# The mixture of experts at the end of a two-layer decoder: routing to combination as one program, rows gathered by indirect DMA

**Profiler page.** The page is one execution under the profiler, slowest core; times in us unless marked ns, Lnnn a source line. Parts: engine busy times, 40 slices in busy tenths (PEclk is TensorE's granted clock), DMA queues, the critical chain, the costliest instruction groups (busy, mean ns, idle before and its releaser), DMA issues. The chain is left out here.

```text
span 1136.6 us, 15562 instructions
## 1 busy us (share of the span) xinstructions
PE 922.9 (81%) x4764; PEld 688.4 (61%) x4764; DVE 609.7 (54%) x1494; ACT 371.4 (33%) x863; POOL 314.1 (28%) x422
## 2 busy tenths in 40 slices
PE   7658999979978899999998995788785666989870
PEld 6434556567757787877785773456452554666650
DVE  5756899724436855566622544788854421222227
ACT  3415666713324323223310221444341102333313
POOL 8301222301111222122200113343411371434324
PEclk9968999979989999999998997898976787999985
DMA  6753332051000000000005900000001322333224
GB/s 239 222 145 98 93 89 55 2 214 70 1 1 1 1 1 1 1 1 0 0 1 231 225 1 0 1 1 1 1 1 74 121 98 70 94 89 93 85 97 148
DMA packets 47508, 75.68 MB, mean 67 GB/s; under 512 B 10832, under 2 KB 37840, under 8 KB 46544
## 3 DMA queue, kind: packets, MB, share of 16 engines
q1 hardware_dynamic: 42576, 64.17, 18.1%
q0 software_dynamic: 4864, 10.64, 2.7%
HBM read 49.46 MB, written 25.21 MB: 66 GB/s over the span
## 5 line engine op out<-in xcount | busy, mean ns | idle before, releaser
L1120 PE MATMUL ff_u<-XT,pack 128*128 128x256 f32 (+1 forms) x640 | 147.0, 383 | 16.1 <-DVE ff_hidden L1306 15.4
L1120 PEld LDWEIGHTS ff_u<-XT,pack 128*128 128x128 f32 x640 | 118.7, 190 | 40.7 <-DVE ff_hidden L1306 24.6
L683 DVE TENSOR_REDUCE at_neg_max<-at_row 128x2 f32<-128x512 f32 x128 | 84.6, 676 | 33.2 <-PE at_row L511 32.8
L238 POOL TENSOR_SCALAR n_spread<-n_moments 128x2 f32<-128x2 f32 x40 | 9.0, 224 | 297.1 <-DVE n_moments L212 296.9
L1179 ACT ACTIVATE ff_act<-ff_u 128x256 f32<-128x256 f32 (+1 forms) x80 | 33.8, 426 | 168.0 <-PE ff_u L1120 167.9
L629 ACT ACTIVATE at_probs<-at_col 128x512 f32<-128x512 f32 x128 | 69.5, 596 | 50.7 <-PE at_col L526 50.6
L1143 PE MATMUL ff_y<-pack,ff_hidden 128*128 128x256 f32 x368 | 81.1, 380 | 1.9 <-DVE ff_hidden L1313 1.9
L2323 PE MATMUL ex_u<-pack,ex_x_t 128*128 x192 | 67.9, 477 | 15.7 <-issue 14.4
L1143 PEld LDWEIGHTS ff_y<-pack,ff_hidden 128*128 128x128 f32 x368 | 69.2, 190 | 11.7 <-DVE ff_hidden L1313 2.7
L2281 POOL DMA_INDIRECT expert_out<-ex_y_sb,ex_going x48 | 47.0, 980 | 88.9 <-ACT ex_y_sb L2367 88.9
L1306 DVE TENSOR_TENSOR ff_hidden<-ff_act,ff_u 128x256 f32<-128x256 f32 x64 | 26.7, 417 | 75.7 <-ACT ff_act L1179 75.6
(11 more groups left out here) (307 smaller groups left out, 2002.5 us busy)
## 6 DMA issues: line engine op xcount, KB each, us to landing
pack<-in_pack SPq DMA_DIRECT2D x1, 6424.0 KB, 20.4
ex_rows<-sorted_rows SPq DMA_DIRECT2D x48, 128.5 KB, 2.1
sorted_rows<-zeros SPq DMA_DIRECT2D x1, 6144.0 KB, 39.1
pack<-in_pack SPq DMA_DIRECT2D x1, 4352.0 KB, 14.7
m_down<-in_pack SPq DMA_DIRECT2D x1, 4096.0 KB, 12.2
co_got<-expert_out SPq DMA_DIRECT2D x8, 512.0 KB, 3.9
parts_q<-ph_parts_q SPq DMA_DIRECT2D x8, 384.0 KB, 2.8
parts_k<-ph_parts_k SPq DMA_DIRECT2D x8, 384.0 KB, 3.6
```

The lines of the kernel that those rows point to most:

```text
L683: eng.tensor_reduce(neg_max[:, t, G * g + 2 * pair:G * g + 2 * pair + 2], bank_row[:, 2 * pair:2 * pair + 2, :], AX.X, ALU.max, negate=Tru ...
L1120: last = eng.matmul(bank_u[u % 2][:, w, :], weights[:, i, col:col + P], c.XT[:, bass.ds(i * B * S + S * b.n, S)], start=i == 0, stop=i == ...
```

**Timings so far.**

| what | before |
|---|---|
| time, median of 3 runs | 1140.75 us |
| the profiled execution: its own time, its span | 1139.16 us, 1136.6 us |
| TensorE matmul busy (PE) | 922.9 us, 81% |
| VectorE busy (DVE) | 609.7 us, 54% |
| ScalarE busy (ACT) | 371.4 us, 33% |
| GpSimd busy (POOL) | 314.1 us, 28% |
| granted TensorE clock, mean | 0.911 of full speed |
| TensorE busy and clock, 875 to 898 us (routing) | 9.18 of 23 us, 0.58 |
| the same, 898 to 945 us (rows sent, shared expert) | 29.87 of 47 us, 0.86 |
| the same, 945 to 1100 us (tiles) | 130.62 of 155 us, 0.95 |
| the same, 1100 to 1137 us (combination) | 10.18 of 37 us, 0.64 |

**Task.**

```python
def _L1_xattn_ref(x, cond, wq, bq, wkv, bkv, wp, bp):
    ...
    q = _qdq(x) @ _qdq(wq).T + bq
    ...
    attn = jax.nn.softmax(jnp.einsum('bnhd,bmhd->bhnm', q, k) * scale, axis=-1)
    o = jnp.einsum('bhnm,bmhd->bnhd', attn, v).reshape(B, N, C)
    out = _qdq(o) @ _qdq(wp).T + bp

def _L1_ffn_ref(x, gate_w, w_gate, w_up, w_down, sw_gate, sw_up, sw_down, expert_bias):
    ...
    logits = flat @ gate_w.T
    probs = jax.nn.softmax(logits, axis=-1)
    biased = logits + expert_bias
    _, top_idx = jax.lax.top_k(biased, K)
    top_w = jnp.take_along_axis(probs, top_idx, axis=-1)
    top_w = top_w / jnp.sum(top_w, axis=-1, keepdims=True)
    combine = jnp.sum(jax.nn.one_hot(top_idx, E, dtype=flat.dtype) * top_w[..., None], axis=1)
    out = jnp.zeros_like(flat)
    for e in range(E):
        out = out + combine[:, e:e + 1] * _swiglu(flat, w_gate[e], w_up[e], w_down[e])
    out = out + _swiglu(flat, sw_gate, sw_up, sw_down)
...
x = _layernorm(x + _L0_xattn_ref(...))
...
x = _layernorm(x + _L1_xattn_ref(...))
x = _layernorm(x + _L1_ffn_ref(...))
```

**Modification.** Routing, shared expert, tiles and combination become one block. Each token's row is stored twice by plain DMAs to a tensor `rows` while rounded attention runs. VectorE builds one-hot matrices of every pair's tile and lane, and 32 bf16 products on TensorE turn them into the source row of each place in a tile; GpSimd gathers a tile's rows by an indirect DMA, and its stores stay. All eight batches of the shared expert come before the tiles; ScalarE copies their banks and GpSimd multiplies and adds. TensorE loads one expert's number at a time, behind the first product of the tile before. `expert_out` is laid out by expert choice before token, so that the fetches of the combination move pieces of 1 KB instead of 2 KB. The clearing of `sorted_rows` goes. In rounded attention the tiles of tokens are turned into another bank and the products come in another order; in the first cross attention GpSimd copies the context's keys beside the tokens' and one product makes both scores.

```diff
+                def gather_keys(b):
+
+                    if b.past(2):
+                        eng.wait_ge(pe_scores, b.back(2).count(2, 2))
+                    eng.tensor_copy(keys[b.par][:, :, S:KEYS], c.x0_g[:, :, CTX * b.n:CTX * (b.n + 1)]).then_inc(pool_keys, 1)
+                laps(eng, [(gather_keys, (0,)), (norm.pool(eng), (2,))], B)
...
+        c.rows_kept = c.sem("rows_kept")
+        kept_rows = c.d_rows.rearrange("(t k p) d -> p t k d", p=P, k=KE)
+
         with nc.Block() as block:
+            @block.sync
+            def _(eng):
+                def keep_rows(b):
+                    eng.wait_ge(norm.pool_scale, b.count(norm.POOL_PER, norm.KEPT))
+                    for k in range(KE):
+                        eng.dma_start(kept_rows[:, 2 * b.n:2 * b.n + 2, k, :], rows_of(b)).then_inc(c.rows_kept, 16)
+                laps(eng, [(keep_rows, (0,))], B)
...
                 def turn_x(a):
                     eng.wait_ge(pool_round, a.count(2, 2))
-                    if a.past(1):
-                        eng.wait_ge(act_x, a.back(1).count(1, 1))
-                    if a.past(2):
-                        eng.wait_ge(dve_rows, a.back(2).count(1, 1))
-                    turn_tiles(c, eng, bank_a, x_round[a.par]).then_inc(pe_x, 1)
-
-                def project_q(a):
-                    eng.wait_ge(act_x, a.count(1, 1))
                     if a.past(1):
                         eng.wait_ge(act_q, a.back(1).count(1, 1))
                     if a.past(4):
                         eng.wait_ge(act_logits, a.back(4).count(1, 1))
+                    turn_tiles(c, eng, bank_q, x_round[a.par]).then_inc(pe_x, 1)
+
+                def project_q(a):
+                    eng.wait_ge(act_x, a.count(1, 1))
                     for j in range(DC):
                         for i in range(DC):
                             last = eng.matmul(bank_q[:, j, :], weight[0][:, i, j * P:(j + 1) * P], x_t[:, i, :],
...
+                def turn_o(z):
+                    eng.wait_ge(act_o, z.count(1, 1))
+                    if z.past(1):
+                        eng.wait_ge(dve_rows, z.back(1).count(1, 1))
                     turn_tiles(c, eng, bank_a, o_t).then_inc(pe_rows, 1)
...
                     if b:
                         turn_probs(b, 0)
                     if y:
@@ -1741,25 +1746,23 @@
                     if b:
                         turn_probs(b, 2)
                         turn_probs(b, 3)
-                    if z:
-                        turn_rounded(z)
                     if a:
                         score(a, 0)
                         score(a, 1)
                     if z:
-                        out(z)
+                        turn_rounded(z)
                     if a:
                         score(a, 2)
-                    if b:
-                        pv(b)
+                    if z:
+                        out(z)
                     if y:
                         router_logits(a, y)
                     if a:
                         score(a, 3)
                     if b:
-                        turn_o(a, b)
-
-                eng.wait_ge(c.in_mixture, 48)
+                        pv(b)
+
+                eng.wait_ge(c.in_mixture, 16)
...
+                eng.tensor_scalar(tile[:, :], place[:, :], 1 / P, 0.5 / P - 0.5, ALU.mult, ALU.add).then_inc(dve_route, chain.one())
+                eng.wait_ge(dve_route, chain.so_far())
+                eng.tensor_scalar(tile[:, :], tile[:, :], ROUND, None, ALU.add).then_inc(dve_route, chain.one())
+                eng.wait_ge(dve_route, chain.so_far())
+                eng.tensor_scalar(tile[:, :], tile[:, :], ROUND, None, ALU.subtract).then_inc(dve_route, chain.one())
+                eng.wait_ge(dve_route, chain.so_far())
+                eng.scalar_tensor_tensor(lane[:, :], tile[:, :], float(-P), place[:, :], ALU.mult, ALU.add).then_inc(dve_route, chain.one())
+                eng.wait_ge(dve_route, chain.so_far())
+                for n in range(CHUNKS):
+                    at = slice(n * CHUNK, (n + 1) * CHUNK)
+                    lanes, tiles = [P, CHUNK, P], [P, CHUNK, MTILES]
+                    eng.tensor_tensor(tile_hot[:, at, :], c.iota[:, 0:MTILES].unsqueeze(1).broadcast_to(tiles),
+                                      tile[:, at].unsqueeze(2).broadcast_to(tiles), ALU.is_equal).then_inc(dve_route, chain.one())
+                    eng.tensor_tensor(lane_hot[:, at, :], c.iota[:, 0:P].unsqueeze(1).broadcast_to(lanes),
+                                      lane[:, at].unsqueeze(2).broadcast_to(lanes), ALU.is_equal).then_inc(dve_route, chain.one())
+                    eng.wait_ge(dve_route, chain.so_far())
+                    eng.tensor_tensor(tile_from[:, at, 0, :], tile_hot[:, at, :],
+                                      c.iota[:, 1 + n * CHUNK:1 + (n + 1) * CHUNK].unsqueeze(2).broadcast_to(tiles),
+                                      ALU.mult).then_inc(dve_route, chain.one())
+                    eng.tensor_scalar(tile_from[:, at, 1, :], tile_hot[:, at, :], c.lane_less, None, ALU.mult).then_inc(dve_route, chain.one())
+                    HOT[n] = chain.k
...
                 eng.tensor_scalar(c.tile_expert[:, :], expert[:, :], float(E - 1), None, ALU.min).then_inc(dve_route, chain.one())
-                eng.wait_ge(dve_route, chain.so_far())
+
+                eng.wait_ge(pe_route, INVERSE)
+                eng.tensor_copy(found[:, :, :], bank_i.rearrange("p (k n) -> p k n", k=2)).then_inc(dve_route, chain.one())
...
+
+                def inverse(n):
+                    eng.wait_ge(dve_route, HOT[n])
+                    for s in range(n * CHUNK, (n + 1) * CHUNK):
+                        last = eng.matmul(bank_i, lane_hot[:, s, :], tile_from[:, s, :, :].rearrange("p k n -> p (k n)"),
+                                          start=s == 0, stop=s == SLOTS_E - 1)
+                    if n == CHUNKS - 1:
+                        last.then_inc(pe_route, 1)
+
+                def share_up(b, k):
+                    if b:
+                        eng.wait_ge(s_act_u, 2 * (b - 1) + k + 1)
+                    for w in range(2):
+                        for i in range(DC):
+                            last = eng.matmul(bank_su[k][:, w, :], (c.s_gate, c.s_up)[w][:, i, k * P:(k + 1) * P],
+                                              c.XT[:, i * B * S + S * b:i * B * S + S * (b + 1)], start=i == 0, stop=i == DC - 1)
+                    last.then_inc(s_pe_u, 1)
+
+                def share_down(b):
+                    eng.wait_ge(s_pool_h, 2 * (b + 1))
+                    if b > 1:
+                        eng.wait_ge(s_act_y, b - 1)
+                    for t in range(2):
+                        for k in range(2):
+                            last = eng.matmul(bank_sy[b % 2][:, t, :], s_hidden[b % 2][:, k, t * P:(t + 1) * P],
+                                              c.s_down[:, k, :], start=k == 0, stop=k == 1)
+                    last.then_inc(s_pe_y, 1)
+
+                for b in range(B):
+                    share_up(b, 0)
+                    if b == 1:
+                        ranks()
+                    share_up(b, 1)
+                    if b:
+                        share_down(b - 1)
+                    if b == 4:
+                        for n in range(CHUNKS):
+                            inverse(n)
+                share_down(B - 1)
+
                 eng.wait_ge(dve_init, 2)
...
+                def load_expert(n):
+                    held[n] = eng.value_load(c.tile_expert[0:1, n:n + 1], min_val=0, max_val=E - 1)
 
...
                     last.then_inc(pe_u, 1)
+                    if n.low + 1 < MTILES:
+                        load_expert(n.low + 1)
...
+                def share_silu(b):
+                    for k in range(2):
+                        eng.wait_ge(s_pe_u, 2 * b + k + 1)
+                        if b:
+                            eng.wait_ge(s_pool_h, 2 * (b - 1) + k + 1)
+                        eng.activation(s_silu[k][:, :], bank_su[k][:, 0, :], ACT.Silu)
+                        eng.activation(s_up[k][:, :], bank_su[k][:, 1, :], ACT.Copy).then_inc(s_act_u, 1)
+
+                def share_y(b):
+                    eng.wait_ge(s_pe_y, b + 1)
+                    if b > 1:
+                        eng.wait_ge(s_pool_x, b - 1)
+                    eng.activation(s_y[b % 2][:, :, :], bank_sy[b % 2], ACT.Copy).then_inc(s_act_y, 1)
+
+                for b in range(B):
+                    share_silu(b)
+                    if b:
+                        share_y(b - 1)
+                share_y(B - 1)
+
                 def keep_x(n):
...
+                def share_hide(b):
+                    for k in range(2):
+                        eng.wait_ge(s_act_u, 2 * b + k + 1)
+                        if b > 1:
+                            eng.wait_ge(s_pe_y, b - 1)
```

(81 more changed lines are left out.)

445 lines of the change are left out of this document (134 added, 311 removed).

**Effect.** Run time went down by 4.8%.

The kernel after takes 1086.24 us, the median of four runs from 1084.01 to 1087.96 us, beside 1140.63 us for the kernel before in the same comparison. The ratio is 0.9523, with a 95% interval of 0.9504 to 0.9541: 4.8% faster, 12 us under the forecast of 1098 us. The profiled execution's span is 1082.2 us where that of before was 1136.6 us.

What follows compares the result with a forecast made beforehand. It took TensorE's work to bound the stretch before the tiles and the tiles, with GpSimd's 123 us under TensorE's 132 us. Terms of −12, −12, −8, −9 and −1 us sum to −42 us: 1098 us, range 1075 to 1122.

Steps and rivals of the forecast that it cites:

- the five places: Stretch before the tiles −12 us, tiles −12, end −8, rounded attention −9, context attention with row stores −1.
- Before the tiles: Routing to first tile: sending stores and barrier go, eight shared batches (44 us) come ahead; tiles start near 932, 12 us earlier.
- The tiles: Expert tiles, 146.2 us: one register load behind each product hides most of TensorE's 14.4 us "issue" idle, minus 12 us.
- TensorE's 132 us: In the tiles, GpSimd's 96 gathers and stores at 1.28 us, 123 us, were to stay under this TensorE time.
- The queueing that I had feared: Tiles: register load not hidden, GpSimd's gathers and stores queue; 4.0 us a tile instead of 2.75, 1158 us; slower 0.05.
- The end: Last store to first sum of the combination: no barrier or shared batches, about 5 of 13.3 us remain, minus 8 us.
- Rounded attention: The new order avoids TensorE's 19.2 us wait for rows that free a shared bank, VectorE close behind: minus 9 us.
- Context attention and the row stores: Context attention and the stores of rows, taken together: minus 1 us.

**Why the prediction was right, and where its sum was off.**

The kernel got 54.4 us faster by the profile (1136.6 to 1082.2 us; by the runs 1140.63 to 1086.24 us), where I had forecast 42 us, with 1098 us as the likeliest time and 1075 to 1122 us as the range. The direction and the five places were right; the terms were mis-sized, and one cost was missing. Three terms were too small (by 7.5, 7.8 and 3.4 us) and two too large (by 2.4 and 3.7 us), so the sum is nearer than its terms partly by luck.

**The main causes** are two, of 20 us each. GpSimd no longer sends rows one store after the other ahead of the tiles, and the shared expert starts together with routing: from routing to the first turned tile it takes 48.2 instead of 67.7 us. And TensorE no longer stands still for expert numbers: the tiles fell from 145.2 to 125.4 us. Runs show most of both. With half of the sending stores left out of the kernel before, the first of these stretches fell by 13.9 us, until the shared expert ended it. With the numbers of four tiles loaded at once again, in the new kernel, the tiles took 140.9 us, 15.5 us more, and the kernel 1100.93 us.

**Before the tiles: forecast −12 us, measured −19.5 us.** The step was that TensorE's own work would fill the stretch, and it does: 50.15 us busy of 50.2 us, and 10.1 us less with two of the eight shared batches left out. The size was wrong in its terms. I had put 59 us together from 44 us for eight shared batches, 9 us for the small products, 2 us of transposes and 4 us of low clock; from 875 us that gives 934 us, and I wrote 932. Batches follow one another every 5.2 us (41.4 us for eight), less than the sum of their two rows. The ranks took 0.27 and 1.80 us, the counts 0.55 us and the inverse 1.56 us, 4.2 us in all, and the transposes 1.9 us. The low clock cost about 3 us: the first 24 product records took 8.43 us, where the later pace of 3.62 us for 16 gives 5.43 us. Together that is 50.5 us.

**The tiles: forecast −12 us, measured −19.8 us.** I had read the 14.4 us of "issue" idle as the whole cost of the loads, less a rest. The products' starts tell more: every fourth came 4.08 us after the one before instead of 2.49 us, 1.6 us and not 1.2 us for each of twelve loads. The sequencer's records agree: 1.63 us from a load of four numbers to the instruction behind it, of which the load itself is 0.33 us and what follows for each number 0.29 us. Also the old stretch began cold: it had 9.9 us to the first store, at a granted clock of 0.61, against 6.8 us at 1.00.

I had held that GpSimd's gathers and stores, 123 us for all, stay under TensorE's 132 us. The 123 us were right, but the 132 us were TensorE's old time less the idle row. Without the waits TensorE needs 2.49 us a tile (120 us), and GpSimd's two indirect DMAs need 2.57 us, which is the distance of the stores over most of the stretch. So GpSimd now sets the pace there, by a little. The buffers carry the difference at first; twice near the end TensorE's products start 3.04 and 3.20 us apart, when ScalarE waits up to 2.33 us for a store to land. Over the whole stretch the products start 2.53 us apart on average, about 2 us in all above TensorE's own pace. The queueing that I had feared, 4.0 us a tile with GpSimd's gathers and stores behind each other, did not come.

**The end: forecast −8 us, measured −5.6 us.** The first sum came 7.9 us sooner after the last store, as worked out. 4.4 us of that lie before the first fetch (2.5 instead of 6.9 us after the store), where GpSimd's DRAIN at the end of the tiles' block, 3.97 us, had stood; the other 3.5 us lie between fetch and sum and were not tested. What my sum lacked is the DRAIN at the end of the new, single block: 8.21 us after 96 indirect DMAs, from 1073.76 to 1081.97 us, where the wait for the last output ended at 1077.33 us. It was 2.66 us after 32 and 3.97 us after 48 in the kernel before. Cut into three blocks, the new kernel has it between store and fetch instead (+6.6 us there, −4.4 us at the end). From the first sum to the end the net was +2.3 us, so the sums themselves, with no shared batches between them, gave about 2 us back.

**Rounded attention: forecast −9 us, measured −5.3 us in the profile and −3.4 us in the time when it alone is put back.** The step was right that the wait for the shared bank goes, 19.2 us in six waits. But VectorE is busy 122 of the stretch's 162 us, both before and after, and TensorE now waits 20.8 us for it in three other places, where it had waited 3.9 us. 2.5 of the 5.3 us go with a higher granted clock in this one profile.

**Context attention and the row stores: forecast −1 us, measured −4.4 us in context attention; not tested alone.** The products of 64 columns took 0.275 us each, not a quarter of the 0.379 us that those of 256 columns took. One product of 320 columns, 0.433 us, replaces the two, and TensorE's busy time for the scores fell from 25.8 to 18.6 us.

**GpSimd beside VectorE.** The Trainium skill says on "GPSIMD Engine Reference", section "Key points", that GpSimd shares its SBUF interfaces with VectorE and contends with VectorE instructions that have two SBUF inputs. By that rule VectorE's work on the one-hot matrices would slow GpSimd's share of the shared expert, and the trace agrees: the same product of 128x256 took GpSimd 0.72 us at the least and 1.62 us beside that work, and one of VectorE's comparisons took from 0.55 to 1.59 us. It changed no time, since TensorE stayed busy 16.00 of the 16 us from 882 to 898 us. On "VectorE: DVE Perf Modes", section "The DRAIN you can't avoid", the Trainium skill tells of two kinds of DRAIN, one behind each VectorE operation and the runtime's own at the start and end of a kernel, about 12 ns on all engines. GpSimd's DRAIN at the end of a block, 8.21 us after 96 indirect DMAs, is neither of them.

**What to carry to other kernels.**

A register that the next product needs is loaded behind the product before it: the same load cost 0.6 us a tile right in front and nothing that can be seen there. Before a stage is fused or emptied, add up what its busiest engine will do next at the pace of its rows without their waits, for every engine; the engine that was safe at the old pace may be the limit at the new one. And count the DMAs that GpSimd issues in a block, because the block's end waits for its DRAIN.

**What the hardware showed that I had not expected.**

- GpSimd's DRAIN at a block's end grows with the DMAs that GpSimd issued in the block: 1.36 us for 16 indirect ones, 2.66 us for 32, 3.97 us for 48 and 8.21 us for 96, about 0.08 us for each, as an estimate from these. 32 plain DMAs gave 2.7 us as well. It ran on for 8.21 us though the last indirect DMA had landed 30 us before, and it can outlast the last output.
- A load of registers costs TensorE by their number too: 0.6 us for one right in front of a product, 1.5 us for four. The load instruction itself takes 0.30 us for one and 0.33 to 0.37 us for four; the rest is in the sequencer's instructions behind it, 0.29 us for each number.
- A product's recorded time does not shrink in proportion to its columns: 0.275 us for 64 and 0.379 us for 256 columns of f32.
